# The order of two groups of score matmuls within a sub-step of a fused adaLN block

## What was changed

In each sub-step the call of `scores_for_max` for pair p + 1 now stands ahead of the call of `scores_for_exp` for pair p. No instruction is added, removed or resized, and the instruction order of the other engines is as it was.

```diff
@@ -742,10 +742,10 @@
                         g_transposed(p - 1)
                     if t >= 12 and on(p - 1):
                         experts_up(p - 1, (t - 12) // 2, t % 2)
+                    if on(p + 1):
+                        scores_for_max(p + 1, (u + 1) % RING, t)
                     if on(p):
                         scores_for_exp(p, u, t)
-                    if on(p + 1):
-                        scores_for_max(p + 1, (u + 1) % RING, t)
                     if t == 9 and on(p + 1):
                         maxima_transposed(p + 1, 0)
                     if t >= 2 and on(p):
```

## The program it belongs to

```python
h = _layernorm(x) * (1 + ca) + sa
q, k, v = ...                                   # h @ W + b, segments of 128, 16 heads of 16
out = _attn(q, k, v)
kd = k[:, :, :, dil_idx, :]                     # every fourth key
vd = v[:, :, :, dil_idx, :]
for off in range(1, NN + 1):                    # NN = 2
    for sign in (-1, 1):
        n = seg_ids + sign * off
        valid = (n >= 0) & (n < S)
        nc = jnp.clip(n, 0, S - 1)
        cross = _attn(q, kd[:, nc], vd[:, nc])
        out = out + jnp.where(valid[None, :, None, None, None], cross * w, 0.0)
x = x + ga * (out @ Wo + bo)
...                                             # layer norm, 8 experts, the two best of each row
```

## Baseline

| | |
|---|---|
| time, median of 3 (lowest to highest) | 2508.55 us (2505.28 to 2508.95) |
| the profiled execution's own time | 2506.25 us |
| its span | 2504.5 us |
| mean granted TensorE clock | 0.981 |
| busy: TensorE matmuls / weight loads | 97% / 87% |
| busy: VectorE / ScalarE / GpSimd | 84% / 66% / 49% |
| chain of waits, share by engine | PE 94%, DVE 2%, DMA 1%, POOL 1% |

### One profiled run, no edit

One profiled execution on the slowest core, in us unless ns is written; L12 is line 12 of the kernel. 1 busy time (PEld: TensorE's weight loads), 2 busy tenths in 40 slices (PEclk: granted clock), 3 DMA queues, 4 the chain that ended last, 5 costly groups with the idle time before them and its releaser, 6 DMA issues.

```text
span 2504.5 us, 69348 instructions
## 1 busy us (share of the span) xinstructions
PE 2439.1 (97%) x25064; PEld 2177.9 (87%) x25064; DVE 2110.0 (84%) x5471; ACT 1650.6 (66%) x3559; POOL 1224.2 (49%) x1235
## 2 busy tenths in 40 slices
PE   4899999999999999999999999999999999999997
PEld 4788898898898898889889889889889889889886
DVE  5678888888888888888888888888888888888884
ACT  4466666666676676666667666666666666666652
POOL 4345455455455455455455455445445545545432
PEclk8689999999999999999999999999999999999999
DMA  8544654554654654653553564464464464464410
GB/s 157 86 73 79 101 77 82 102 79 79 103 82 78 100 85 78 97 89 77 94 89 79 92 97 72 90 99 73 87 100 76 85 101 77 83 101 77 73 40 24
DMA packets 226866, 213.69 MB, mean 85 GB/s; under 512 B 47184, under 2 KB 217816, under 8 KB 226528
## 3 DMA queue, kind: packets, MB, share of 16 engines
q1 hardware_dynamic: 226528, 209.26, 49.6%
HBM read 80.90 MB, written 22.37 MB: 41 GB/s over the span
## 4 chain that ended last, share of the span: by engine, by line
PE 94%; DVE 2%; DMA 1%; POOL 1%; issue 1%; SPq 1%; ACT 0%; POOLq 0%; DVEq 0%; ACTq 0%
PE ps_o L695 18%; PE ps_d L478 14%; PE ps_d L479 12%; PE ps_d L480 12%; PE ps_o L706 6%; PE ps_s L675 5%; PE ps_m L655 5%; PE ps_s L677 5%; PE ps_m L657 4%; PE ps_d L618 3%; PE ps_d L558 3%; PE ps_o L713 2%; PE ps_o L699 2%; PE ps_d L610 2%; PE ps_d L589 1%; PE ps_d L524 1%
## 5 line engine op out<-in xcount | busy, mean ns | idle before, releaser
L1056 DVE TENSOR_REDUCE mx<-ps_m 128x16 f32<-128x512 f32 x1024 | 698.8, 683 | 51.4 <-PE ps_m L657 46.8
L829 ACT ACTIVATE probs<-ps_s 128x512 f32<-128x512 f32 x1024 | 592.9, 592 | 156.6 <-PE ps_s L677 153.5
L695 PE MATMUL ps_o<-v_blk,probs 128*128 128x68 f32 x4096 | 660.8, 279 | 1.9 <-DVE o_grp L1074 1.1
L695 PEld LDWEIGHTS ps_o<-v_blk,probs 128*128 128x128 f32 x4096 | 555.3, 194 | 2.7 <-issue 1.5
L655 PE MATMUL ps_m<-KS,QS 96*128 96x128 bf16 x2048 | 345.9, 222 | 18.3 <-ACT KD L809 16.7
L675 PE MATMUL ps_s<-QS,KS 106*128 106x128 bf16 x2048 | 349.3, 224 | 2.0 <-DMA QS<-mT 2.0
L1306 POOL TENSOR_TENSOR s_act<-s_act,wexp 128x512 f32<-128x512 f32 x128 | 133.5, 1043 | 443.9 <-DVE wexp L1139 281.7
L657 PE MATMUL ps_m<-KD,QS 96*128 96x128 bf16 x2048 | 341.5, 220 | 0.0
L677 PE MATMUL ps_s<-QS,KD 106*128 106x128 bf16 x2048 | 341.1, 220 | 0.0
L675 PEld LDWEIGHTS ps_s<-QS,KS 106*128 106x128 bf16 x2048 | 190.5, 100 | 94.8 <-issue 81.6
L1074 DVE TENSOR_TENSOR o_grp<-ps_o,rsum 128x320 f32<-128x320 f32 x512 | 251.6, 491 | 17.5
(11 more groups left out here) (139 smaller groups left out, 6537.6 us busy)
## 6 DMA issues: line engine op xcount, KB each, us to landing
KS<-parts SPq DMA_DIRECT2D x384, 128.0 KB, 4.7
QS<-parts SPq DMA_DIRECT2D x384, 128.0 KB, 6.2
gates<-g_scr SPq DMA_DIRECT2D x64, 384.0 KB, 3.7
v_dil<-v_scr SPq DMA_DIRECT2D x256, 68.0 KB
x_in<-in_L_attn_x_dram SPq DMA_DIRECT2D x64, 256.0 KB, 4.2
x_res<-in_L_attn_x_dram SPq DMA_DIRECT2D x64, 256.0 KB, 2.7
out_dram<-x_res SPq DMA_DIRECT2D x64, 256.0 KB, 4.7
QS<-mT SPq DMA_DIRECT2D x256, 20.0 KB
```

Of the source, the lines that this page charges most:

```text
L695: mm = nc.tensor.matmul(bank[:, at:at + 4 * VW], pr[:, 1, :], v_blk[:, i, k * HP + j, :, :].rearrange("p g w -> p (g w)"), start=True, sto ...
L829: nc.scalar.activation(probs[:, t % PROBS, :, :, :].rearrange("p k n q -> p (k n q)"), ps_s[t % 2][:, :], ACT.Exp).then_inc(exp_done, 1)
L1056: nc.vector.tensor_reduce(mx[:, i, j, :, :].rearrange("p k s -> p (k s)"), ps_m[t % 2][:, :].rearrange("p (s n) -> p s n", n=ND), AX_X, AL ...
```

## On the chip

About level: a run takes 0.21% more time than it did.

| | before | after |
|---|---|---|
| time, median (lowest to highest) | 2506.54 us (2503.26 to 2510.85), 20 runs | 2511.10 us (2508.97 to 2516.10), 20 runs |
| ratio, after to before | | 1.0021, 95% interval 1.0014 to 1.0028 |
| the profiled execution's own time, span | 2506.25 us, 2504.5 us | 2516.10 us, 2514.3 us |
| mean granted TensorE clock | 0.981 | 0.979 |

The change costs 0.21%, 5.3 us of 2506.54 (interval 3.5 to 7.0 us). The profiled execution of after is the longest of its twenty runs, so the spans differ by more (9.8 us) than the medians do.

What follows compares the result with a forecast made beforehand. TensorE was taken to bound the kernel. To 2508.55 us the forecast added 16 x 0.24 = 4 us of waits, less a little from filling the pipeline, giving 2512 us, range 2505 to 2521 us.

Steps and rivals of the forecast that it cites:

- TensorE bounds the kernel and the moved matmuls are free in themselves: Steady state, 1000 to 1500 us: TensorE busy all 500 us; earlier maxima or later exponentials by themselves gain nothing.
- placing the maxima's scores first makes TensorE reach the wait 0.24 us sooner: Sub-step 8, pairs with three key copies: maxima's scores could start at 1227.00, stalling TensorE 0.32 us, 0.24 more than before.
- the end of the key copies does not move: ScalarE, sub-steps 7 to 8: exponential and copies run back to back, so the copies still end at 1227.26 us.
- pairs with two copies escape: Sub-step 8, three pairs in four: two copies of 0.6 us each end at about 1226.66, before TensorE's 1227.00.
- The way to a slower end that the prediction named: Key copies of nearly every pair too late: 64 x 0.3 us makes 19 us, so 2528 us; chance of slower 0.30.

## Review

### Why the prediction was right, and where one step of it failed

The outcome is what was forecast: 2512 us predicted, 2511.10 us measured; 4 us predicted to be lost, 4.6 us by the medians and 5.3 us by the ratio. That the two times agree within 0.9 us is partly luck. The sum started from 2508.55 us, the median of three runs of the kernel before, and twenty runs have theirs at 2506.54, 2.0 us lower; and its cost was too small, since the wait whose growth it put at 0.24 us grew by 0.41, which over the prediction's 16 pairs is 6.6 us and not 4. That is still inside the interval of the measured loss, 3.5 to 7.0 us.

**The main cause.** In the kernel before TensorE is busy all the time in the steady state (500.00 us of 500), so moving a maximum earlier gains nothing. It loses at one wait: at sub-step 8 the scores for the maxima need the copies of every fourth key that ScalarE makes, and in every fourth pair there are three copies instead of two. In one such pair the wait was 0.08 us in the kernel before and is 0.51 us now; over 52 pairs TensorE's work takes 5.65 us more, and 13 waits that each grew by 0.40 to 0.42 us are 5.3 us of it. With the old order put back in sub-steps 6 and 8 alone, those 52 pairs take 1940.47 us, against 1940.69 before and 1946.34 with the change.

**That TensorE bounds the kernel and the moved matmuls are free in themselves** held. VectorE's idle time ahead of its maxima fell from 51.4 to 36.6 us and ScalarE's ahead of its exponentials rose from 156.6 to 211.9 us; with the order changed in all but sub-steps 6 and 8 both shifts are there too (37.5 and 187.2 us), and the kernel took 2503.39 us, not slower than before (ratio 0.9989, interval 0.9980 to 0.9998).

**That placing the maxima's scores first makes TensorE reach the wait 0.24 us sooner** held: with the new order in sub-step 8 alone the wait was 0.31 us, where 0.32 had been worked out, and the 52 pairs took 2.81 us more.

**That the end of the key copies does not move** is the step that failed. It was argued from the exponential of sub-step 7 and the copies running back to back on ScalarE, and the later scores for the exponentials were held to be harmless, since ScalarE had room for them. The two do run back to back, but the back-to-back chain begins one sub-step earlier, at the exponential of sub-step 6. In the kernel before, its scores came just as ScalarE was free; coming second, they let ScalarE stand idle for 0.25 us, and 3.4 us of work without a pause (that exponential, a high-part copy, the value blocks, the exponential of sub-step 7) carried this to the key copies. With sub-step 8 in its old order and the others in the new, TensorE still waited 0.28 us there and the 52 pairs took 3.04 us more. So the wait grew by 0.43 us in the pair shown (0.41 in most), not by 0.24. The two parts, 2.81 and 3.04 us, add up to 5.85 us, against 5.65 for the whole.

**That pairs with two copies escape** held, but barely. In one such pair of the changed kernel the copies end at 446.84 us and TensorE starts the scores at 446.92, which is its own pace. Where TensorE waits for the copies it starts 0.05 to 0.06 us behind their end; in the pairs with two copies it is 0.08 or 0.09 us, from the fifth pair to the sixty-second. With the new order in sub-step 8 alone it was 0.29 to 0.31 us: the later exponential of sub-step 6 used up the rest. Had the copies ended a tenth of a microsecond later still, the other 48 pairs would have begun to pay too. The way to a slower end that the prediction named, 2528 us with nearly every pair waiting, was that near.

**Small things.** The lag behind the kernel before grows by another 0.13 us once in sixteen pairs, three times in the 52 pairs, from two sub-steps behind sub-step 8 on; this is 0.4 of the 5.65 us. It is there with sub-step 8 alone put back, and gone with 6 and 8 put back and with the new order only in 8. So it goes with the order in sub-step 6, and by what path stays open. At the end of the kernel 0.7 us comes back: the lag falls from 9.28 us in the sixtieth pair to 8.60 in the sixty-third. It does so too with the order changed in all but sub-steps 6 and 8; no run looks into why.

### What to carry to other kernels

When a change makes one engine reach a wait sooner, look at what the releaser is doing, and follow its chain back to the last point where that engine was itself released by the first one: the same reordering may push the release later as well, and the two shifts add. A wait that occurs only in pairs of one phase costs by its count (here 16 of 64), so work out the phase from the code before multiplying. And on an engine that the profile calls 100% busy, short waits show in the starts of its instructions against their pace, not in its busy share.

### What was not expected of the hardware

The filling of the pipeline differs from execution to execution by about as much as the whole effect. A matmul that comes once per pair starts in the fifth pair at 285.42 us in the profiled execution before. It came 2.9 us earlier (282.57) with only sub-step 8 put back in the old order, and 2.7 us later (288.09) with the new order only there, though both lose about the same afterwards. The runs of the kernel before alone spread over 7.6 us in the first twenty and over 11.2 us in the 29 beside the experiments. Steady-state effects of 3 us are therefore told apart by the distance of two rows in a trace, and hardly by the times: the kernel with 2.81 us more in its 52 pairs was timed at a ratio of 1.0002 (0.9990 to 1.0014).

Much of that spread goes with TensorE's granted clock. Of the 29 runs of the kernel before, the three with a mean clock of 0.983 took 2499.31 to 2500.96 us, the nine at 0.981 took 2503.73 to 2508.93, and the six at 0.979 took 2507.06 to 2510.55. From 285 to 2440 us the clock is 1.00 in the traces of the kernel before, of the change and of the three kernels with sub-steps put back, so the clock differs between them in the filling and the emptying alone: in the first 130 us it is 0.75 in the trace that reaches the fifth pair first (282.57 us), and 0.71 in the two that reach it last (288.09 and 288.64). Runs of a like mean clock show the same 3 us as the rows of a trace do: with the new order only in sub-step 8 the median at 0.983 is 2503.16 us, and 2500.24 before.
